# Expert outputs of a mixture-of-experts layer: written block by block and gathered per token, in place of being scattered per choice

## What was changed

Buckets keep the 256 values and 32 weights of a row and no ids (320 floats become 288). SyncE writes the 128 output rows of a block to a dense area in DRAM whose first row comes from a fourth number in the block table, and SyncE's loop now issues a load and a write for each block. GpSimd does no scatter in the loop; for each token tile and choice it gathers 128 rows (96 gathers) into the ring, by indices that DVE computes while the shared expert runs. The number of phases goes from five to nine; the last two hold one token tile each. The dense area is cleared beforehand in five parts, and all tiles are summed by DVE.

```diff
-    ROW = D + 2 * E
+    ROW = D + E
...
-    PHASE_ENDS = (1, 2, 3, 4, 5)
-    PH = len(PHASE_ENDS)
+    CUTS = [[2], [2], [2, 4], [2, 4], [2], [1, 2]]
+    PHASE_TILES = [b * TS + t0 + cut for (b, t0, nt), cuts in zip(CHUNKS, CUTS) for cut in cuts]
+    PH = len(PHASE_TILES)
     V5 = PH * E
-    UNROLL_AT = 64
+    UNROLL_AT, LONG = 48, 112
...
+            for n in range(NCH - 1):
+                part = slice(n * BLOCKS // (NCH - 1), (n + 1) * BLOCKS // (NCH - 1))
+                sp.wait_ge(s_gp, n + 1)
+                sp.dma_start(outputs_ap[part.start * P:part.stop * P].rearrange("(j p) d -> p j d", p=P),
+                             PADT[:, 0:D].unsqueeze(1).to_broadcast([P, part.stop - part.start, D])).then_inc(s_clear, 16)
...
-                row = sp.value_load(tabs[0:1, bass.ds(j, 1)], min_val=0, max_val=E * CAP - P)
-                sp.dma_start(xs[:, slot, :], bucket_ap[bass.ds(row, P), :]).then_inc(s_xs[slot], 16)
+                row = sp.snap(first_rows[u % 4], min_val=0, max_val=PLANE - P)
+                sp.dma_start(xs[:, u % NXS, :], bucket_ap[bass.ds(row, P), :]).then_inc(s_xs[u % NXS], 16)
+            def write_block(j, u):
+                if u % 4 == 0:
+                    sp.reg_load(first_outputs, tabs[0:1, bass.ds(j + 3 * P, 4)])
+                sp.wait_ge(s_y, j + 1)
+                row = sp.snap(first_outputs[u % 4], min_val=0, max_val=2 * P * P - P)
+                sp.dma_start(outputs_ap[bass.ds(row, P), :], yy[:, u % NY, :]).then_inc(s_ys[u % NY], 16)
...
-            def scatter(j, slot, ready, rows):
-                pool.wait_ge(s_y, ready)
-                pool.reg_add(last_row, zero, end_row)
-                nc.gpsimd.indirect_dma_start(
-                    out=choice_ap[0:rows, :], out_offset=bass.IndirectOffsetOnAxis(ap=meta_id[:, slot, 1:2], axis=0),
-                    in_=yy[:, slot % NY, :], in_offset=None,
-                    bounds_check=last_row, oob_is_err=False).then_inc(s_ys[slot % NY], 16)
+            def gather_outputs(n):
+                all_written(pool, blocks_through(phase_of(n)))
+                pool.wait_ge(s_src, n // TS + 1)
+                if n < RING:
+                    pool.wait_ge(s_resid, B)
+                else:
+                    pool.wait_ge(s_fin, n - RING + 1)
+                for k in range(TOPK):
+                    nc.gpsimd.indirect_dma_start(
+                        out=RINGS[:, n % RING, k, :], out_offset=None, in_=outputs_ap[0:BLOCKS * P, :],
+                        in_offset=bass.IndirectOffsetOnAxis(ap=source[:, n, k:k + 1], axis=0)).then_inc(s_cin[n % RING][k], 16)
...
-                c.add(V.tensor_tensor_scan(rank[:, n, :].rearrange("p t e -> p (t e)"), flat_memb, flat_memb, 0.0, AD, ALU.bypass))
-                c.wait()
-                c.add(STT(PAY_id[:, rows, D + 1::2], rank[:, n, :], float((NT - 1 - tile) * P * TOPK),
-                          idb[:, n].unsqueeze(2).to_broadcast([P, nt, E]), AD, AD))
...
-            c.add(TT(PICKS, quant[:], PER_V.unsqueeze(1).to_broadcast([P, 3, V5]), M))
+            c.add(TT(PICKS, quant[:], PER_V.unsqueeze(1).to_broadcast([P, 4, V5]), M))
             c.wait()
-            c.add(V.tensor_reduce(tabf[:, 0:3], PICKS, X, AD))
+            c.add(V.tensor_reduce(tabf[:, 0:4], PICKS, X, AD))
...
             for b in range(B):
...
+                if b == 0:
+                    output_rows()
+                if b > 0 and b + 1 < B:
+                    output_sources(b - 1)
+            for g in range(B - 2, B):
+                output_sources(g)
...
             for s in range(UNROLL_AT, BLOCKS + 2):
                 step(s, s)
-                for n in range(NT):
-                    if n in ADD_AT and ADD_AT[n] <= s < ADD_AT[n] + TOPK // ADD_RATE[n]:
-                        for _ in range(ADD_RATE[n]):
-                            add_choice(*divmod(adds["done"], TOPK))
+                while adds["done"] < NT * TOPK and ADD_STEP[adds["done"]] <= s:
+                    add_choice(*divmod(adds["done"], TOPK))
...
-            with pe.Fori(LP, UNROLL_AT, LP) as i:
+            with pe.Fori(LP, LONG, LP) as i:
                 for u in range(LP):
                     step(i + u, u)
...
-            for k in range(TOPK):
-                mm(PS[:, 0, 0:D], ident[:], RINGS[:, PE_SUM % RING, k, :], start=(k == 0), stop=False)
-            mm(PS[:, 0, 0:D], ident[:], resid[:, PE_SUM, :], start=False, stop=True).then_inc(s_sump, 1)
```

More of the change, by code:

```diff
@@ L35, in preln_recurrence_moe @@
     CAP = P + N
-    ROW = D + 2 * E
+    ROW = D + E
+    PLANE = E * CAP
     BLOCKS = (N * TOPK + E * (P - 1)) // P
@@ L49, in preln_recurrence_moe @@
     NCH = len(CHUNKS)
-    PHASE_ENDS = (1, 2, 3, 4, 5)
-    PH = len(PHASE_ENDS)
+    CUTS = [[2], [2], [2, 4], [2, 4], [2], [1, 2]]
+    PHASE_TILES = [b * TS + t0 + cut for (b, t0, nt), cuts in zip(CHUNKS, CUTS) for cut in cuts]
+    PH = len(PHASE_TILES)
     V5 = PH * E
-    UNROLL_AT = 64
+    UNROLL_AT, LONG = 48, 112
     RING = 6
[L55 to L58, removed]
+    WRITE_LAG = NXS + 3
     xt_d = x.rearrange("b (t p) d -> b p t d", p=P)
@@ L62, in preln_recurrence_moe @@
     bucket = nc.dram_tensor("bucket_rows", (E * CAP, ROW), f32)
-    choice = nc.dram_tensor("choice_rows", (1 + N * TOPK, D), f32)
+    outputs = nc.dram_tensor("bucket_outputs", (2 * P * P, D), f32)
     bucket_ap = bucket.ap()
-    choice_ap = choice.ap()
-    choice_t = choice_ap[1:, :].rearrange("(n p k) d -> n p (k d)", p=P, k=TOPK)
+    outputs_ap = outputs.ap()
     ctx = ExitStack()
@@ L106, in preln_recurrence_moe @@
         resid = sb("resid", [P, NT, D])
-        ROWS = sb("payload_and_xn2_t", [P, NT * ROW + B * KD * SEQ])
+        ROWS = sb("payload_and_xn2_t", [P, max(NT * ROW + B * KD * SEQ, RING * TOPK * D)])
         PAY = ROWS[:, 0:NT * ROW].rearrange("p (t r) -> p t r", r=ROW)
-        XN2T = ROWS[:, NT * ROW:].rearrange("p (b k n) -> p b k n", b=B, k=KD)
+        XN2T = ROWS[:, NT * ROW:NT * ROW + B * KD * SEQ].rearrange("p (b k n) -> p b k n", b=B, k=KD)
         RINGS = ROWS[:, 0:RING * TOPK * D].rearrange("p (s k d) -> p s k d", s=RING, k=TOPK)
@@ L125, in preln_recurrence_moe @@
         iota_p = sb("iota_p", [P, 1])
-        cbs = sb("bucket_next", [P, NCH + 1, E])
-        quant = sb("block_quantities", [P, 3, V5])
+        cbs = sb("bucket_next", [P, PH + 1, E])
         j128 = sb("block_row_offset", [P, 1])
@@ L149, in preln_recurrence_moe @@
         memb = sb("member", [P, TS, E], bf16)
-        rank = sb("rank", [P, TS, E])
-        idb = sb("row_id_base", [P, TS])
-        dpos = sb("dpos", [P, TS, E])
+        dpos = sb("dpos", [P, NT, E])
         dv = sb("dest_sorted", [P, TS, 8])
         dest = sb("dest", [P, NT, TOPK], i32)
+        source = sb("output_rows", [P, NT, TOPK], i32)
         sent_g = sb("group_sentinels", [P, TOPG])
         sent_e = sb("expert_sentinels", [P, 2])
-        tabf = sb("tabf", [P, 6])
-        tabs = sb("tabs", [1, 3 * P], i32)
+        tabf = sb("tabf", [P, 10])
+        tabs = sb("tabs", [1, 4 * P], i32)
         xs = sb("block_rows_s", [P, NXS, ROW])
@@ L165, in preln_recurrence_moe @@
         yy = sb("block_out_s", [P, NY, D])
-        meta = sb("block_meta", [P, NMETA, 2])
-        meta_id = meta[:, :, :].bitcast(i32)
-        PAY_id = PAY.bitcast(i32)
+        meta = sb("block_meta", [P, NMETA, 1])
         SHG = [AB[:], IN_OUT[:]]
@@ L172, in preln_recurrence_moe @@
         PROD = [after_loop[:, n * SEQ:(n + 1) * SEQ] for n in range(4)]
[L173 to L184, removed]
+        before_loop = yy[:, :, :].rearrange("p s d -> p (s d)")
+        quant = before_loop[:, 0:4 * V5].rearrange("p (q v) -> p q v", q=4)
+        BLK_I = [before_loop[:, n * V5:(n + 1) * V5].bitcast(i32) for n in (4, 5)]
+        OUT0 = before_loop[:, 6 * V5:6 * V5 + E]
+        in_weights = ws[:, :, :].rearrange("p s c -> p (s c)")
+        UPTO = in_weights[:, 0:(PH + 1) * E].rearrange("p (q e) -> p q e", e=E)
+        DONE = in_weights[:, (PH + 1) * E:(PH + 1) * E + V5 + 1]
+        SPLIT = before_loop[:, 4 * V5:4 * V5 + NT * E].rearrange("p (t e) -> p t e", e=E)
+        PER_V, CUM, OPENED = (after_loop[:, n * V5:(n + 1) * V5] for n in range(3))
+        PICKS = after_loop[:, 3 * V5:7 * V5].rearrange("p (q v) -> p q v", q=4)
         PS = ctx.enter_context(nc.psum_tensor("PS", [P, 8, 512], f32))
@@ L244, in preln_recurrence_moe @@
         s_pad = sem("padding_written")
+        s_clear = sem("outputs_cleared")
         s_shgp = sem("shared_gate_up_psum")
@@ L257, in preln_recurrence_moe @@
         s_y = sem("block_out")
-        s_ys = [sem(f"block_scattered{i}") for i in range(NY)]
-        s_cin = [sem(f"choices_loaded{i}") for i in range(NT)]
+        s_ys = [sem(f"block_written{i}") for i in range(NY)]
+        s_src = sem("output_rows_known")
+        s_cin = [[sem(f"choice{k}_in_ring{i}") for k in range(TOPK)] for i in range(RING)]
         s_fin = sem("token_tile_summed")
-        s_sump = sem("token_tile_psum")
```

(183 more changed lines are left out.)

20 lines of the change are left out of this document (4 added, 16 removed).

## The computation

```python
w, idx = _gate(xf, gate_w)                       # 6 of 32 experts, weights sum to 2.5
c = zeros((T, E)).at[arange(T)[:, None], idx].add(w)
g = einsum('td,eid->tei', xf, w11)
u = einsum('td,eid->tei', xf, w33)
act = silu(g) * u
y = einsum('tei,te,edi->td', act, c, w22)
shared = silu(xf @ sw1.T) * (xf @ sw3.T) @ sw2.T
x = x + y + shared
```

## Where the time went without the edit

| | |
|---|---|
| time, median of 3 (lowest to highest) | 553.31 us (540.94 to 553.43) |
| profiled execution: its own time, its span | 538.78 us, 536.9 us |
| TensorE, VectorE, ScalarE, GpSimd busy | 73%, 55%, 48%, 43% of the span |
| chain that ended last | TensorE 59%, VectorE 13%, unknown queue 9%, ScalarE 8%, issue 6%, DMA 3% |
| output scatters by GpSimd | 127, 1001 ns each |
| bucket scatters by GpSimd | 96, 1044 ns each |
| DMA traffic | 87.70 MB, mean 163 GB/s |

### Profiler output for the unedited kernel

The page is one execution under the profiler, slowest core; times in us unless marked ns, Lnnn a source line. Parts: engine busy times, 40 slices in busy tenths (PEclk is TensorE's granted clock), DMA queues, the critical chain, the costliest instruction groups (busy, mean ns, idle before and its releaser), DMA issues.

```text
span 536.9 us, 9145 instructions
## 1 busy us (share of the span) xinstructions
PE 392.2 (73%) x2120; PEld 307.1 (57%) x2121; DVE 294.6 (55%) x990; ACT 257.7 (48%) x585; POOL 230.1 (43%) x242
## 2 busy tenths in 40 slices
PE   3778779297637624929788888877888888898764
PEld 2634547265525411526577777766777777787653
DVE  4676889997824225011244435444456556566583
ACT  2877885868401220000255546455555545565430
POOL 1000007267765746720044554544445554454550
PEclk9989778759565785959999999999999999999896
DMA  8940002123598723331044545545478558858814
GB/s 276 395 154 0 0 1 99 49 87 123 195 426 329 273 95 111 122 111 47 14 143 134 156 144 146 162 133 152 145 247 272 171 159 277 278 172 247 276 55 156
DMA packets 41850, 87.70 MB, mean 163 GB/s; under 512 B 7204, under 2 KB 32295, under 8 KB 41296
## 3 DMA queue, kind: packets, MB, share of 16 engines
q1 hardware_dynamic: 28384, 54.77, 32.5%
q0 software_dynamic: 10704, 30.07, 15.1%
q10 hardware_dynamic: 2720, 2.40, 1.5%
HBM read 49.81 MB, written 39.71 MB: 167 GB/s over the span
## 4 chain that ended last, share of the span: by engine, by line
PE 59%; DVE 13%; another core or an unknown queue 9%; ACT 8%; issue 6%; DMA 3%; ACTq 0%; SPq 0%; POOL 0%; DVEq 0%; POOLq 0%
PE PS L1228 23%; PE PS L1235 11%; PE PS L1220 6%; PE PS L1121 4%; PE PS L1076 3%; PE PS L1165 3%; PE PS L1178 3%; DMA resid<-in_x 2%; ACT block_silu_t L617 2%; DVE block_hidden_t L985 2%; PE PS L1113 1%; PE PS L1111 1%; DVE st L682 1%; PE PS L1099 1%
## 5 line engine op out<-in xcount | busy, mean ns | idle before, releaser
L441 POOL DMA_INDIRECT choice_rows<-block_out_s,block_meta x127 | 127.2, 1001 | 162.6 <-DVE block_out_s L992 124.6
L427 POOL DMA_INDIRECT bucket_rows<-payload_and_xn_t,dest x96 | 100.3, 1044 | 129.0 <-DVE dest L874 100.9
L1228 PE MATMUL PS<-block_rows_t,block_gate_up_weights 128*128 128x128 f32 x1016 | 137.9, 279 | 2.0 <-ACT block_rows_t L630 1.1
L1228 PEld LDWEIGHTS PS<-block_rows_t,block_gate_up_weights 128*128 128x128 f32 x1016 | 124.2, 193 | 6.2 <-ACT block_rows_t L630 3.5
L1235 PE MATMUL PS<-expert_weights,block_hidden_t 128*128 x254 | 80.1, 397 | 40.1 <-DVE block_hidden_t L985 37.9
L625 ACT ACTIVATE block_gate_up_weights<-expert_weights 128x512 f32 x127 | 80.0, 630 | 20.8 <-issue 16.4
L985 DVE TENSOR_TENSOR block_hidden_t<-block_silu_t,PS 128x128 f32<-128x128 f32 x127 | 36.4, 286 | 75.5 <-ACT block_silu_t L617 66.9
L617 ACT ACTIVATE block_silu_t<-PS 128x128 f32<-128x128 f32 x127 | 34.9, 274 | 86.4 <-PE PS L1228 77.1
L1235 PEld LDWEIGHTS PS<-expert_weights,block_hidden_t 128*128 128x128 f32 x254 | 38.6, 192 | 46.8 <-issue 46.7
L992 DVE TENSOR_SCALAR block_out_s<-PS,block_meta 128x256 f32<-128x256 f32 x127 | 60.9, 480 | 4.6 <-PE PS L1235 4.0
L630 ACT ACTIVATE block_rows_t<-PS 128x256 f32<-128x256 f32 x127 | 47.2, 372 | 9.9 <-PE PS L1220 9.4
(11 more groups left out here) (185 smaller groups left out, 467.8 us busy)
## 6 DMA issues: line engine op xcount, KB each, us to landing
block_rows_s<-bucket_rows SPq DMA_DIRECT2D x127, 160.0 KB
payload_and_xn_t<-choice_rows SPq DMA_DIRECT2D x16, 768.0 KB, 4.9
bucket_rows<-pad_rows SPq DMA_DIRECT2D x1, 5120.0 KB, 26.3
expert_weights<-in_experts SPq DMA_DIRECT2D x1, 4224.0 KB
expert_weights<-in_experts SPq DMA_DIRECT2D x1, 3456.0 KB
expert_weights<-in_experts SPq DMA_DIRECT2D x1, 2688.0 KB, 18.8
resid<-in_x SPq DMA_DIRECT2D x4, 512.0 KB, 9.2
choice_rows<-block_out_s,block_meta POOLq DMA_INDIRECT x127
```

The lines of the kernel that those rows point to most:

```text
L427: nc.gpsimd.indirect_dma_start(out=bucket_ap[:, :], out_offset=bass.IndirectOffsetOnAxis(ap=dest[:, t, k:k + 1], axis=0), in_=PAY[:, t, :] ...
L441: nc.gpsimd.indirect_dma_start(out=choice_ap[0:rows, :], out_offset=bass.IndirectOffsetOnAxis(ap=meta_id[:, slot, 1:2], axis=0), in_=yy[:, ...
L1228: ins = mm(PS[:, 2 + r, g * P:(g + 1) * P], ws[:, r, (2 * k + g) * P:(2 * k + g + 1) * P], xT[:, r, k * P:(k + 1) * P], start=(k == 0), st ...
```

## On the chip

Slower: a run takes 8.9% more time than it did.

The changed kernel takes 590.68 us (median of 10, 585.02 to 605.59) against 543.24 us (median of 10, 537.55 to 553.43): it is slower, by a ratio of 1.089 with a 95% interval of 1.082 to 1.096. (The ratio compares undisturbed executions only; both kernels have others that are a few per cent longer.) The profiled execution took 587.38 us, with a span of 585.6 us.

What follows compares the result with a forecast made beforehand. The prediction took TensorE as the loop's nearest bound, 1.54 us a step undisturbed. From the profiled 538.8, 538.8 - 10 - 1 + 4 + 3 - 1 gave about 534 us, stated as 537 because other executions ran longer; range 512 to 558.

Steps and rivals of the forecast that it cites:

- The loop's gain: Loop over the blocks: without GpSimd's scatters the first 43 blocks give back half their possible stall time, nothing later, -10 us.
- the 20 us: First 43 blocks of the loop: the most they can give back if scatter traffic causes stalls, 43 x 0.46 us.
- The step that failed: Loop from about block 43: 96 gathers come in, TensorE's step is untouched, and no gain or loss is counted.
- The way to the other side: Loop after block 43: shared SyncE queue and additions waiting for gathers cost 25 us, about 570 us; slower had chance 0.18.
- The end: After the loop: block write, six gathers, a landing and one addition take about 11 us instead of 12.1, -1 us.
- Ahead of the loop: Before the loop: block table +4 us, gather indices +3 us, dropped ids -1 us.
- The table: Block table ahead of the loop: reduction grows from 0.66 to 1.6 us; with multiplication and smaller operations, +4 us.
- The +3 us for the indices: Ahead of the loop: gather indices squeeze into VectorE's work between shared-expert stages, +3 us.
- the -1 us for the dropped ids: Ahead of the loop: leaving out the ids gives back 1 us.

## Review

### Why the prediction was wrong: a gather was priced by GpSimd's own time

The main cause of the slowdown is that indirect DMAs on GpSimd hold up the other engines, and far more so when they come in a row. From the first transpose to the last down projection the loop over the blocks grew from 254.4 to 308.1 us, +53.7 us; with the 96 gathers left out, the same changed loop took 197.6 us. So the gathers cost the loop 308.1 - 197.6 = 110.5 us, 1.23 us for each of the 90 that fall in it. With the gathers replaced by plain loads of the same size from the same queue the loop took 198.3 us and the kernel 475.24 us; with indirect gathers of rows in order it took 309.0 us. The indirect form makes the stalls, not the bytes, the queue or the addresses.

- **The loop's gain, forecast as -10 us.** The prediction saw that 0.46 us a block went to stalls, and gave the scatters a share in them: half, and in the first 43 blocks alone. The cause fits the runs, and the half was too little: ahead of the first gather a block took 1.55 us (586 matmuls, 48.8 blocks, in 75.6 us), where the kernel before took 1.94 (526 matmuls, 43.8 blocks, in the first 85.1 us), so 43 blocks gave back some 17 of the 20 us. An estimate of what a scatter cost is (254.4 - 197.6) / 127 = 0.45 us; no run took the scatters alone out of the kernel before, and the change also shortens its rows.
- **The step that failed** is the one behind it: from block 43 on, 96 gathers of about 1 us each on an engine with time to spare were given no price for the others. The scatters were given a share in the stalls, and gathers are the same kind of operation, so they needed a price too: at the 0.46 us a block that the prediction itself had read, 96 of them are 44 us. And their order was not weighed: the scatters came as blocks were finished, the gathers come twelve in a row, 1.25 us apart, as soon as a phase is written. Dealt out one to a block, the same gathers gave a loop of 227.7 us, (227.7 - 197.6) / 79 = 0.38 us for each of those that fell in it, and a kernel of 515.59 us, 0.969 of the kernel before (0.954 to 0.985). In a dozen in a row, 41 matmuls were done in 18 us, where the loop without gathers did 142 in the same stretch.
- **A second price came with the stalls: TensorE's clock.** In the first dozen the granted clock was 1.00 up to 340 us, while TensorE had done less and less (6 matmuls from 337 to 340), and 0.50, the level of 1.2 GHz, from there to 352 us, the first 2.5 us of TensorE's renewed work included; by 355 us it was back at 1.00. Over the loop it averaged 0.83; without gathers, with plain loads and with spread gathers it stayed at 1.00. TensorE was busy for 223.7 us of the loop with the gathers and for 197.2 without, so some 27 of the 110.5 us are slower work and the rest standing.
- **The way to the other side was named for the wrong reasons.** The prediction's slow case, 570 us, was to come from loads and writes on one queue and from additions that wait for gathers. Without gathers the step was 1.55 us with both transfers on SyncE's queue, and the additions waited 3.5 us in all.
- **The end, forecast as -1 us, came out at +3.3 us, by a term that was not in the sum.** From the start of the last down matmul to the landing of the last store it was 536.5 - 519.3 = 17.2 us before and 580.5 - 564.7 = 15.8 after: -1.4 us. The terms that were summed came out close together (write 1.73 us for an estimated 2.3, last gather's landing 2.72 for 2.3, but 6.6 us from the first gather's start to the last one's, where about 1 us each was reckoned). The span, though, ended only when GpSimd was done, at 585.4 us, 4.7 us after SyncE. With plain loads it was 3.9 us; without either, GpSimd was done before the loop began.
- **Ahead of the loop, forecast as +6 us.** The table was sized rightly: from its first operation to its copy, 203.46 to 210.49 us became 201.20 to 212.43, +4.2 us for an estimated +4; the reduction took 1.36 us for an estimated 1.6. The +3 us for the indices and the -1 us for the dropped ids can't be read apart. Still the loop began 8.3 us earlier: the table began 2.3 us earlier, and what follows it was 10.2 us shorter. Of these, 6.8 us are a wait of TensorE ahead of one stage of the shared expert, 10.4 us before and 3.6 after, and 2.8 us that stage's 16 matmuls (6.47 us before, 3.72 after). In the kernel before that wait is for a ScalarE silu that starts at 236.8 us, at least 9.0 us after the matmuls that it reads, while GpSimd does bucket scatters every 1.26 us until 232.8. It looks like the stalls that the changed kernel then had in its loop, and it was there to be read beforehand. But across runs whose work ahead of the loop is the same or nearly so, it began anywhere from 251.4 to 273.3 us, so this part isn't put down to the change. That the bucket scatters cause such waits too is likely and wasn't tried.

The sum by the profiled spans: -8.3 us ahead of the loop, +53.7 in it, +3.3 behind it, 48.7 us.

The Trainium skill, SBUF — State Buffer, section "Who interferes with whom", says of contention for that memory's ports: "PE and ACT never wait on anyone." The run time of ScalarE's weight copy agrees (630 ns before and after). The stalls of 9.55 us on ScalarE and 8.74 us on TensorE in one dozen of gathers lie ahead of instructions; no run here shows whether a port is behind them, so they neither bear the sentence out nor contradict it.

What in the indirect form holds the others up is open. The windows show that it is not the amount of DMA traffic (0.50 to 0.54 of the engines' time in the gather stretches, 0.82 to 0.90 with harmless plain loads). The traces show where it bites: it is ScalarE's operations behind TensorE's matmuls that start late, by 101.7 us in all over the loop and not at all with plain loads, and the rest follow. Whether the matmuls end late or ScalarE learns of it late can't be told, as the profile models the ends of matmuls.

### What to carry to other kernels

Price an indirect DMA on GpSimd by what it takes from the other engines, not by GpSimd's idle time: here 0.38 us for each of those dealt out one to a block, 1.23 us for each in a row of twelve. Leave room between them, or use plain transfers where the rows are in order; the spreading alone took the kernel from 1.089 of the time before to 0.969. When a trace shows stalls that no transfer or engine accounts for, look for what runs at the same time on the engine off the path, and find a stretch where it is idle to read the undisturbed step.

### What the runs showed of the hardware that was not expected

- Twelve indirect gathers of 128 rows of 1 KB, 0.95 us each with gaps of 0.30 us, left 41 matmuls, 11 ScalarE and 9 VectorE operations and 7 SyncE transfers in 18 us, where the loop without gathers had 142, 36, 45 and 24; twelve plain loads of the same size in 6.42 us did not slow TensorE at all (18.00 of 18 us busy).
- The harm isn't proportional: with about one gather to a block of 1.9 us the loss was 1.9 - 1.55 = 0.35 us a block, with twelve in a row 1.23 us a gather over the whole loop.
- GpSimd was done 8.9 us after the end of its last gather, in the changed kernel (576.5 to 585.4 us) as with spread gathers (500.7 to 509.7), and ended both spans 4.9 us after the last store had landed.
